# Late leaky parts on ScalarE alone, and another order of the groups in layer 1's first two blocks

**Profiler page.** The page is one execution under the profiler, slowest core; times in us unless marked ns, Lnnn a source line. Parts: engine busy times, 40 slices in busy tenths (PEclk is TensorE's granted clock), DMA queues, the critical chain, the costliest instruction groups (busy, mean ns, idle before and its releaser), DMA issues.

```text
span 1584.9 us, 42248 instructions
## 1 busy us (share of the span) xinstructions
PE 1340.7 (85%) x18313; PEld 724.7 (46%) x18576; DVE 1036.5 (65%) x1665; ACT 1144.0 (72%) x1109; POOL 357.6 (23%) x593
## 2 busy tenths in 40 slices
PE   6579769788988988898889899898958958989896
PEld 3233323334433433333343344333323338989896
DVE  7866878767887786778778877877735362322233
ACT  0689879889999999999999999999959920000000
POOL 1211332322232332323232423322112110000000
PEclk9799989999999999999999999999989978989998
DMA  7977999999999999999999999999947694978780
GB/s 194 191 137 137 235 179 203 161 214 158 207 174 216 185 178 219 173 214 164 220 171 211 174 219 180 183 211 170 197 75 138 127 191 156 387 264 299 245 298 22
DMA packets 135333, 304.17 MB, mean 192 GB/s; under 512 B 31953, under 2 KB 32017, under 8 KB 135017
## 3 DMA queue, kind: packets, MB, share of 16 engines
q0 software_dynamic: 79824, 219.58, 74.8%
q1 hardware_dynamic: 53017, 77.62, 15.2%
q10 hardware_dynamic: 2304, 4.20, 0.7%
HBM read 386.88 MB, written 66.91 MB: 286 GB/s over the span
## 4 chain that ended last, share of the span: by engine, by line
issue 32%; ACT 26%; PE 24%; DMA 9%; DVE 7%; POOL 1%; SPq 0%; POOLq 0%; DVEq 0%; ACTq 0%
ACT prob L794 18%; PE ps L981 16%; ACT ps L785 6%; PE ps L969 5%; DMA edges<-edge 3%; DMA edge<-adj_t 3%; DVE best L526 2%; DMA off<-rowst 2%; PE ps L1045 1%; DVE off L511 1%; DVE ps L533 1%; ACT rowst L810 1%; PE ps L987 1%; DMA ent<-ent_t 1%; POOL off L397 0%
## 5 line engine op out<-in xcount | busy, mean ns | idle before, releaser
L794 ACT ACTIVATE prob<-ps,t_lo 125x1024 f32<-125x1024 f32 x528 | 580.7, 1100 | 75.5 <-PE ps L969 74.8
L981 PE MATMUL ps<-prob,ent 125*32 125x256 f32 x8448 | 573.0, 389 | 14.7 <-ACT denT L803 14.7
L785 ACT ACTIVATE ps<-s_bc,t_hi 125x1024 f32<-125x1024 f32 x500 | 558.8, 1118 | 15.8
L969 PE MATMUL ps<-off,negrow 128*128 128x512 bf16 x793 | 264.2, 388 | 145.7 <-DVE ps L533 38.4
L981 PEld LDWEIGHTS ps<-prob,ent 125*32 125x32 f32 x8448 | 222.2, 110 | 337.7 <-issue 187.5
L981 PE MATMUL ps<-prob,ones 125*32 125x256 f32 x4224 | 328.8, 383 | 1.9 <-issue 1.9
L526 DVE TENSOR_TENSOR best<-best,off 125x2048 bf16<-125x2048 bf16 x264 | 321.3, 1217 | 1.1
L1045 PE MATMUL ps<-adjb,off 125*128 125x129 f16 x4224 | 251.4, 224 | 36.1 <-DVE ps L729 18.4
L511 DVE TENSOR_SCALAR off<-adjb,code 125x1024 bf16<-125x1024 bf16 x528 | 238.4, 492 | 49.8 <-PE ps L969 45.1
L1045 PEld LDWEIGHTS ps<-adjb,off 125*128 125x128 fp8e4 x4224 | 250.1, 100 | 37.4 <-issue 30.2
L408 POOL DMA_DIRECT2D edges<-edge x214 | 123.5, 577 | 603.7 <-DVE edge L521 594.3
(11 more groups left out here) (122 smaller groups left out, 472.3 us busy)
## 6 DMA issues: line engine op xcount, KB each, us to landing
adjb<-adj_t POOLq DMA_DIRECT2D x264, 512.0 KB, 15.7
edges<-edge POOLq DMA_DIRECT2D x231, 256.0 KB, 13.8
off<-edges SPq DMA_DIRECT2D x77, 768.0 KB, 5.3
edge<-adj_t POOLq DMA_DIRECT2D x33, 512.0 KB, 8.6
s_bc<-s_row SPq DMA_DIRECT2D x8, 512.0 KB, 7.9
ent<-ent_t SPq DMA_DIRECT2D x1, 2112.0 KB, 8.4
x_d<-x SPq DMA_DIRECT2D x8, 260.0 KB, 19.8
xs<-x_t SPq DMA_DIRECT2D x8, 256.0 KB, 12.0
```

What stands on the lines that cost most here:

```text
L785: A.activation(score[g % 2][0:J], s_bc[0:J, b % 2, :], ACT.Relu, bias=t_hi[0:J, jt:jt + 1]).then_inc(relu_in, 1)
L794: A.activation(prob[0:J, g % PROBS, :], score[g % 2][0:J], ACT.Exp, bias=t_lo[0:J, jt:jt + 1]).then_inc(prob_in, 1)
L969: ins = M(score[g % 2][:, h * HALF:(h + 1) * HALF], negrow[:, :], off[:, at + h * HALF:at + (h + 1) * HALF], start=False, stop=True, skip_ ...
L981: ins = M(ps[r * COL:(r + 1) * COL, 4 + k // 2, k % 2 * QUART:(k % 2 + 1) * QUART], side, pr[:, r * QUART:(r + 1) * QUART], start=fresh an ...
```

**Old kernel.**

| | us |
| --- | --- |
| measured time, median of 3 (1588.6 to 1595.56) | 1589.49 |
| the profiled execution's own time | 1586.72 |
| its span | 1584.9 |
| ScalarE busy (72%) | 1144.0 |
| TensorE matmuls busy (85%) | 1340.7 |
| VectorE busy (65%) | 1036.5 |
| last exp of layer 0 ends, about | 1279 |
| first sum of layer 1 starts | 1299.79 |
| VectorE takes the sums of block 0 / 1 / 2 / 3 | 1342.76 / 1372.78 / 1402.79 / 1441.65 |

**Reference program.**

```python
# layer 0: attention over a dense 0/1 adjacency
scores = (Wh @ a1)[:, None] + (We @ a2)[None, :]
e = where(scores > 0, scores, 0.2 * scores)
e = where(adj > 0, e, -9e15)
h = softmax(e, axis=1) @ entity_embs + x
x = layernorm(x + elu(h))
# layer 1: mean over neighbours
a = (adj == 1)
x1 = a @ x / sum(a, axis=1)
x = layernorm(x + concat([x1, x], axis=1) @ weight + bias)
```

**Modification.** VectorE keeps only those leaky parts that come up while its sweep runs, so the last three (two in block 7's second unit, one late in its first) are left to ScalarE. In layer 1, TensorE takes groups 0 to 8 of block 0, then groups 0 to 8 of block 1, then groups 9 and 10 of block 0, then those of block 1; groups 9 and 10 of block 1 have two places of their own. SyncE loads block 1's edges before it stores the last block's rows.

```diff
+LATE = 2
+SOON = GROUPS - LATE
...
-VECTOR = {first_pair(u) * PAIR + t for u in range(U) if UNITS[u][0] for t in BY_VECTOR}
+VECTOR = {first_pair(u) * PAIR + t for u in range(U) for t in BY_VECTOR
+          if UNITS[u][0] and first_pair(u) + t // PAIR + LEAD < TOTAL}
...
         edge2 = [off[:, v * (GROUP * PW // 2):(v + 1) * (GROUP * PW // 2)].bitcast(FP8)
-                 for v in range(GROUPS)]
+                 for v in range(GROUPS + LATE)]
...
-        def edge_load(sp, b, v):
-            sp.dma_start(edge2[v].bitcast(I16).rearrange("p (k n) -> p k n", k=GROUP),
+        def edge_load(sp, b, v, at=None):
+            at = v if at is None else at
+            sp.dma_start(edge2[at].bitcast(I16).rearrange("p (k n) -> p k n", k=GROUP),
                          edges[bass.ds(b * BP + v * GROUP, GROUP)]
-                         .rearrange("k p n -> p k n")).then_inc(e2_ld[v], 16)
+                         .rearrange("k p n -> p k n")).then_inc(e2_ld[at], 16)
...
             for b in range(BLOCKS):
                 if b == BLOCKS - 1:
+                    for k in range(ESLOTS):
+                        sp.wait_ge(edge_st[k], stores_of(k))
+                    sp.wait_ge(score_in, TOTAL * PAIR)
+                    for v in range(LATE):
+                        edge_load(sp, 1, SOON + v, GROUPS + v)
+                    for v in range(SOON):
+                        sp.wait_ge(e2_used, v + 1)
+                        edge_load(sp, 1, v)
                     store_x1(b)
...
-            for k in range(ESLOTS):
-                sp.wait_ge(edge_st[k], stores_of(k))
-            with sp.Fori(1, BLOCKS) as b:
+            with sp.Fori(2, BLOCKS) as b:
...
             for r in range(BP):
-                if r < LEAD:
-                    relus_behind(TOTAL + r)
...
-                dve.wait_ge(e2_used, (b + 1) * GROUPS)
+                dve.wait_ge(e2_used, 2 * SOON + LATE if first else (b + 1) * GROUPS)
...
+            pe.wait_ge(agg_free, 1)
+            for v in range(SOON):
+                pe.wait_ge(e2_made, GROUP * (v + 1))
+                rows_loaded(v)
+                neighbours(0, v, v)
+                if v == 4:
+                    turn_x1(BLOCKS - 1)
+                if v == 5:
+                    weigh_x1(BLOCKS - 1)
+            pe.wait_ge(agg_free, 2)
+            for v in range(SOON):
+                pe.wait_ge(e2_ld[v], 16)
+                neighbours(1, v, v)
+            for v in range(SOON, GROUPS):
+                pe.wait_ge(e2_made, GROUP * (v + 1))
+                rows_loaded(v)
+                neighbours(0, v, v)
+            for v in range(SOON, GROUPS):
+                pe.wait_ge(e2_ld[v + LATE], 16)
+                neighbours(1, v, v + LATE)
...
-            edges_of(0, 0, {5: lambda: turn_x1(BLOCKS - 1), 6: lambda: weigh_x1(BLOCKS - 1)}, True)
             with pe.Fori(0, BLOCKS // 2 - 1) as two:
-                edges_of(two * 2 + 1, 1, {})
-                edges_of(two * 2 + 2, 0, {})
-            edges_of(BLOCKS - 1, 1, {})
+                edges_of(two * 2 + 2, 0)
+                edges_of(two * 2 + 3, 1)
```

More of the change, by code:

```diff
@@ L239, in gnn_program @@
         x1_st = sem("x1_st")
-        e2_ld = [sem(f"e2_ld{v}") for v in range(GROUPS)]
+        e2_ld = [sem(f"e2_ld{v}") for v in range(GROUPS + LATE)]
         x2_clear = sem("x2_clear")
@@ L1029, in _, with neighbours @@
             turn_sums(U - 1)
-            def edges_of(b, n, then, first=False):
+            def neighbours(n, v, at):
+                for t in range(GROUP * PAIR):
+                    for m in range(IT):
+                        ins = M(agg_ps[n][:, m // 3, (m % 3) * XU:(m % 3 + 1) * XU],
+                                edge2[at][0:J, t * IB + m * P:t * IB + (m + 1) * P],
+                                x16_all[:, v * GROUP * PAIR + t, 0:XU], start=False, stop=True,
+                                skip_group_check=True)
+                ins.then_inc(e2_used, 1)
@@ new lines, in rows_loaded @@
+            def rows_loaded(v):
+                due = [k for k in range(BLOCKS) if tiles_ready(k) >= (v + 1) * GROUP * PAIR][0]
+                pe.wait_ge(x2_ld[due], 32 if due < BLOCKS - 1 else 48)
+            pe.wait_ge(agg_free, 1)
[7 more added lines that the diff above has]
+                    weigh_x1(BLOCKS - 1)
@@ L1033, in edges_of @@
+            pe.wait_ge(agg_free, 2)
[9 more added lines that the diff above has]
+                neighbours(1, v, v + LATE)
+            def edges_of(b, n):
                 pe.wait_ge(agg_free, b + 1)
@@ L1034, in edges_of @@
                 for v in range(GROUPS):
[L1035 to L1038, removed]
+                    pe.wait_ge(e2_ld[v], b * 16 if v < SOON else (b - 1) * 16)
                     pe.sem_inc(e2_seen, 1)
-                    if first:
-                        due = [k for k in range(BLOCKS) if tiles_ready(k) >= (v + 1) * GROUP * PAIR][0]
-                        pe.wait_ge(x2_ld[due], 32 if due < BLOCKS - 1 else 48)
@@ L1043, in edges_of @@
[L1043 to L1051, removed]
@@ L1053, in _ @@
-            edges_of(0, 0, {5: lambda: turn_x1(BLOCKS - 1), 6: lambda: weigh_x1(BLOCKS - 1)}, True)
+                    neighbours(n, v, v)
             with pe.Fori(0, BLOCKS // 2 - 1) as two:
-                edges_of(two * 2 + 1, 1, {})
-                edges_of(two * 2 + 2, 0, {})
-            edges_of(BLOCKS - 1, 1, {})
+                edges_of(two * 2 + 2, 0)
+                edges_of(two * 2 + 3, 1)
 def kernel(x, adj, L0_gnn_entity_embs, L0_gnn_W, L0_gnn_a, L1_gnn_weight, L1_gnn_bias):
```

**After the run.** The kernel now needs 2.4% less time.

The changed kernel takes 1553.49 us (median of 4, 1550.13 to 1555.03) against 1591.05 us for the kernel before (median of 4, one execution more than in the table ahead of the change): a ratio of 0.9758, with a 95% interval of 0.9729 to 0.9787. The profiled execution took 1552.84 us, with a span of 1551.0 us, 33.9 less than before.

A forecast was written before the change was run, and what follows sets the result against it. ScalarE was taken to bound until layer 0's last exponential, then TensorE with layer 1's sums. 17.8 - 3.4 + 13 + 6.9 = 34.3 us saved, perhaps 1 us from a steadier clock: 1554 us, range 1545 to 1563.

The forecast's parts named there:

- layer 0's end: ScalarE's last exponential of layer 0: about 14.5 us earlier, its 17.84 us gap gone less 3.4 us for three relus.
- the side pass's tail: End of VectorE's second edge pass, before TensorE's first layer 1 sum: 13 of 18.45 us idle time go.
- the new order: TensorE in layer 1: nine groups of block 1, about 27 us of work, cover the 6.86 us wait for last rows.
- the three relus: Late leaky parts moved to ScalarE in layer 0: three relus of 1118 ns, costing 3.4 us.
- the later blocks and their loop stay as they are: TensorE's layer 1 work after the first blocks: claimed unchanged, with no term in the sum.
- The rival that was named: Edge pass and row loads stay late, last rows' store makes new wait: 1593 us; within 0.5% 0.03, slower 0.01.

**Why the prediction was right, and which of its terms were off.**

The forecast of 1554 us, with 1545 to 1563, was right: 1553.49 us. Its sum of 34.3 us was nearly that of the two profiles (34.9 us), but that is in part luck: of its three terms, layer 0's end gave 16.8 us where 14.4 were forecast, the side pass's tail 5.0 where 13 were, and the new order 13.1 where 6.9 were, and the errors cancel.

**Main cause, the three leaky parts.** With them alone on ScalarE, and layer 1 in its old order, the kernel took 1564.58 us (0.9848 of before); the first sum of layer 1 came 113.6 us after the end of VectorE's sweep over the adjacency. Before, it came 136.6 us after that point, and with the whole change it comes 114.8 us after it. The prediction put this down to two gains: ScalarE's stop of 17.84 us ends, and the second edge pass, in which VectorE takes block 0's adjacency once more, loses its stops. Both are there. Layer 0's last exponential came 16.8 us earlier against the sweep's end where 14.4 were forecast: the three relus cost ScalarE 2.9 us of busy time, near the 3.4 charged, but with the long stop its short waits of 1.03, 0.35 and 0.64 us at VectorE's parts went too. Layer 1's first sum, however, does not wait for layer 0's end: it waits for the last of 33 pairs of the edge pass, in VectorE's queue. That pass took 112.5 us before and takes 90.8 us after, because VectorE no longer stands still, full buffers in hand, while it waits for layer 0 to get as far as the tile whose leaky part it owes (11.82 and 18.05 us before, with the DMA engines at 0.49 and 0.36).

VectorE and ScalarE held each other in turn: ScalarE behind the pass at the first part, the pass behind ScalarE at the others and at the epilogue of block 6. So no single part is the cause. With only the first moved, 9.5 of the 21.8 us to the first sum were saved in the profiled execution, and the kernel took 1570.2 us (median of 4; the profiled one, 1562.23 us, was the quickest), since ScalarE then waited 6.54 us for the second part and VectorE 16.56 us for the third. With only the later two moved, 4.9 us were saved and it took 1569.94 us, since ScalarE stopped for 17.56 us as before, and VectorE for 24.88 us at block 6's transposed sums.

That VectorE holds later work behind a wait is what the Trainium skill says in its page "TensorE: Matmul & The Clock Gate", under "Architectural detail": VectorE's and ScalarE's queues are strictly first in, first out. The trace agrees: the 17.84 us of ScalarE end with a 1.28 us leaky part that stood behind two pairs of the edge pass, the first of which waited 21.40 us for its load, until 1184.67.

**The step that failed: 13 us from the pass's tail.** The prediction had 13 of the 18.45 us for which TensorE stood still before the first sum disappear; 5.0 did (its idle time went to 13.43 us). It also took the pass's last pair to come 17 us behind the last exponential, and the trace has 20.6 (1297.15 less 1276.56). It argued that only loads that compete with the rows' loads would remain late. With the rows' loads held back until the pass was over, the last pair still came 13.9 us behind the last exponential, 15.7 us with them: competition was worth 1.7 us, by one execution of each. In place of it, the pass's own loads, by far the most of what is moved there, keep the DMA engines full (0.94 to 1.09 in every stretch from 1190 to 1278), and where its pairs wait for one load each they come at best some 2.45 us apart. With half the bytes loaded the gap shrank by 5.4 us to 10.3 us, and the kernel took 1544.04 us; the pass was then held by its order instead, 19.10 us at block 6's sums, for which it had waited 3.46 us. At 2.45 us a pair the pass would take 78.4 us, an estimate from its 32 steps, and it took 90.8: how the other 12.4 us divide between other transfers and that order is not shown.

One such load takes 128 x 2048 integers of 4 bytes from HBM, 1.05 MB, which at one per 2.45 us is 428 GB/s; half as many bytes, as bf16, reach the buffers. The Trainium skill's page "DMA: Bandwidth & Descriptors" gives, under "Where 436 GB/s comes from", a ceiling of 435 GB/s for the 16 ports to SBUF, and says that about 358 GB/s bind on the side of HBM. The 428 GB/s lie under the first figure and above the second, so the second did not bind here; which limit sets the 2.45 us is not shown.

**The mis-sized term: 6.86 us from the new order.** It gave 13.1 us from the first sum to the end. The order alone, with the late parts left on VectorE, took 1574.53 us (0.9923 of before), and its stretch from the first sum to the end was 271.4 us against 285.1. Three things make it up. The wait of 6.86 us for the last rows is filled, as forecast. About 2.1 us more come up to block 2's sums (103.0 us from the first sum before, 94.0 after): before, the granted clock was 0.65 in the 8.5 us behind that wait, so TensorE ran partly at its lower level of 1.2 GHz; after, it is 1.00. Those 8.5 us held 101 products, which at the later pace of 528 in 30.0 us would take 5.7: by this estimate the clock cost 2.7 us there, which covers the 2.1. The Trainium skill says the same in "TensorE: Matmul & The Clock Gate", under "HAM oscillation": a wait for a DMA that is long enough sends the next matmuls off at the lower clock. The trace agrees, with 0.65 behind a wait of 6.86 us.

The last 4.1 us refute the prediction's statement that the later blocks and their loop stay as they are. Where TensorE's loop over the later blocks starts its next round, TensorE stops; the two stretches that hold such a stop, from one taking of sums to the next, became shorter (38.86 and 38.56 us to 37.29 and 35.99). Before, TensorE did 14 products after the stop and then stood still for another 1.09 and 1.84 us with no releaser in the trace; after, that second stop is missing. The gain goes with the new order and not with the parts: the order alone had 37.07 and 35.85 us, the parts alone 39.05 and 38.51. What in the loop's code causes it was not found.

**The rival that was named**, a new wait behind the last rows' store (now after nine edge loads), did not come: the store went out at 1307.96 instead of 1325.06 (TensorE's share of the last block's epilogue also moved one group forward), the rows' last loads were issued by about 1317, and TensorE ran without a stop up to block 3.

**What to carry to other kernels.**

When two engines each wait for work in the other's queue, take the whole set of crossings out: removing one moved the wait to the next, and the kernel took 1570.2 us with one of the three parts moved, 1569.94 us with the other two, and 1553.49 us with all. Ask which chain really releases the next stage: here not the stage before it, which ended 13 us earlier, but a side pass whose loads had to keep the DMA engines full, so that the consumer's stops with full buffers cost time that was not made up. And a wait filled with other work can be worth more than its length: here 6.86 us of wait gave about 9 us, by the clock that TensorE kept.

**What had not been expected of the hardware.**

With the second pass's loads at full rate, 14 loads of rows beside them made little difference to the pass: 1.7 us at its end, by one execution with and one without. Moving TensorE's order of work outside a loop shortened stops at the loop's rounds by 4.1 us in sum; after the first of these stops TensorE started at half clock in both kernels (0.50 from 1409.5 to 1415 before, 0.50 from 1407.3 to 1412 after), and after the second one partly so (0.54 from 1478.3 to 1484 before, 0.69 from 1474.5 to 1480 after).
